# One-hot tiles of an edge count made in 16-bit batches, with passes of 15 tiles and another division among the engines

## The edit

- VectorE makes code tiles five at a time, by comparing two 16-bit tensors. The chunk's codes lie in pairs of equal numbers (`gpair`), so that the innermost two elements of each operand are neighbours. The ring holds 15 tiles, and a pass of the loop is 15 chunks in three batches.
- VectorE makes the first 234 local tiles, 26 to an instruction and 126 columns wide, in the same paired form; ScalarE makes the other 96 in groups of four. GpSimd makes none; it writes the column numbers of each window (`wide`).
- The bounds of a window are packed into one word, and the words of all windows are loaded ahead of the first window.
- ScalarE's sums for the normalisation of x stand between the copies of the windows, not ahead of them.

```diff
-STRIDE = 8
+STRIDE = 15
+PART = 5
 PAD = STRIDE - 1
-SPARE = STRIDE
-FRONT = 75
-SHARE = 5
+FRONT = 234
+FRONT_PART = 26
+SHARE = 4
+WIDE = P + 1
...
-        self.ends = sb("ends", [SUPERS, 2, SUB * P], I32)
-        self.f = sb("codes", [SUPERS, 4, SUB * P], F32)
-        self.gcol = sb("gcol", [P, CHUNKS + PAD + SPARE], F32)
-        self.lcol = sb("lcol", [P, CHUNKS + PAD + SPARE], F32)
-        self.iota = sb("iota", [P, W], I16)
-        self.local_hot = sb("local_hot", [P, CHUNKS + PAD + SPARE, P], BF16)
+        with ExitStack() as early:
+            self.ends = early.enter_context(nc.sbuf_tensor("ends", [SUPERS, 2, SUB * P], I32))
+            self.f = early.enter_context(nc.sbuf_tensor("codes", [SUPERS, 4, SUB * P], F32))
+            self.marks = early.enter_context(nc.sbuf_tensor("marks", [SUPERS, 3, WINDOWS], F32))
+            self.meets = early.enter_context(nc.sbuf_tensor("meets", [SUPERS, 2, SUB, WINDOWS], F32))
+            self.line = early.enter_context(nc.sbuf_tensor("line", [1, 6, WINDOWS], F32))
+        self.code_hot = sb("code_hot", [P, STRIDE, W], BF16)
+        self.gpair = sb("gpair", [P, CHUNKS + PAD, 2], I16)
+        self.lpair = sb("lpair", [P, CHUNKS, 2], I16)
+        self.lcol = sb("lcol", [P, CHUNKS], F32)
+        self.near = sb("near", [P, WIDE], I16)
+        self.wide = sb("wide", [P, 3, W], I16)
+        self.local_hot = sb("local_hot", [P, CHUNKS + PAD, WIDE], BF16)
         self.counts = sb("counts", [P, 3, T, W // T], F32)
-        self.square = sb("square", [P, 2, P], F32)
-        self.code_hot = sb("code_hot", [P, STRIDE, W], BF16)
+        self.square = sb("square", [P, 2, SHARE, P], BF16)
         self.zeros = sb("zeros", [P, P], BF16)
-        self.marks = sb("marks", [SUPERS, 3, WINDOWS], F32)
-        self.meets = sb("meets", [SUPERS, 2, SUB, WINDOWS], F32)
         self.few = sb("few", [128, 18], F32)
-        self.line = sb("line", [1, 6, WINDOWS], F32)
-        self.bounds = sb("bounds", [1, 2, WINDOWS], I32)
+        self.bounds = sb("bounds", [1, WINDOWS], I32)
...
-            nc.gpsimd.iota(m.iota[:], [[1, W]], base=0, channel_multiplier=0).then_inc(iota, 1)
-            nc.gpsimd.memset(m.gcol[:, CHUNKS:], -1.0).then_inc(iota, 1)
-            nc.gpsimd.memset(m.lcol[:, CHUNKS:], -1.0).then_inc(iota, 1)
+            nc.gpsimd.iota(m.near[:], [[1, WIDE]], base=0, channel_multiplier=0).then_inc(iota, 1)
+            nc.gpsimd.memset(m.gpair[:, CHUNKS:, :], -1).then_inc(iota, 1)
+            nc.gpsimd.memset(m.local_hot[:, CHUNKS:, :], 0.0).then_inc(iota, 1)
...
+        @block.scalar
+        def _(act):
+            for k in range(3):
+                act.wait_ge(turned, k + 1)
+                nc.scalar.activation(m.lcol[:].rearrange("p (s j) -> p s j", j=SUB)[:, :, k], c.ps[0:P, k, 0:SUPERS], ACT.Copy).then_inc(locals_out, 1)
...
-            for k in range(6):
-                to = (m.lcol if k < 3 else m.gcol)[:, 0:CHUNKS].rearrange("p (s j) -> p s j", j=SUB)
-                link(nc.vector.tensor_copy(to[:, :, k % 3], c.ps[0:P, k, 0:SUPERS]))
+            for k in (3, 4, 5, 0, 1, 2):
+                if k < 3:
+                    v.wait_ge(locals_out, k + 1)
+                to = (m.lpair if k < 3 else m.gpair)[:, 0:CHUNKS, :].rearrange("p (s j) x -> p s j x", j=SUB)
+                link(nc.vector.tensor_copy(to[:, :, k % 3, :], c.ps[0:P, k, 0:SUPERS].unsqueeze(2).to_broadcast([P, SUPERS, 2])))
...
+            low, high = (m.bounds[:].bitcast(I16).rearrange("p (w h) -> p w h", h=2)[:, :, k] for k in range(2))
+            link(nc.vector.scalar_tensor_tensor(low, first, 32.0, rows, ALU.mult, ALU.add))
             link(nc.vector.tensor_scalar(rows, rows, float(STRIDE), None, ALU.mult))
-            link(nc.vector.tensor_tensor(last, first, rows, ALU.add))
             link(nc.vector.tensor_tensor_scan(before, ones, rows, 0.0, ALU.mult, ALU.add))
-
-
-            link(nc.vector.tensor_tensor(before, before, last, ALU.subtract))
-            link(nc.vector.tensor_scalar(m.bounds[:, 1, :], before, float(CHUNKS), None, ALU.add))
-            link(nc.vector.scalar_tensor_tensor(bases, first, 512.0, last, ALU.mult, ALU.add))
-            link(nc.vector.tensor_copy(m.bounds[:, 0, :], bases))
+            link(nc.vector.tensor_tensor(before, before, rows, ALU.subtract))
+
+
+            link(nc.vector.tensor_tensor(before, before, first, ALU.subtract))
+            link(nc.vector.tensor_scalar(high, before, float(CHUNKS), None, ALU.add))
...
-    def bounds(engine, w):
-        both = engine.value_load(m.bounds[0:1, 0, w:w + 1], min_val=0, max_val=512 * CHUNKS - 1)
-        made = engine.value_load(m.bounds[0:1, 1, w:w + 1], min_val=0, max_val=(CHUNKS + PAD) * (WINDOWS + 1))
-        return (engine.snap(both >> 9).with_bounds(min_val=0, max_val=CHUNKS - 1), engine.snap(both & 511).with_bounds(min_val=1, max_val=CHUNKS + PAD), made)
+    def load_bounds(engine):
+        return [engine.value_load(m.bounds[0:1, w:w + 1], min_val=32 << 5, max_val=2 ** 31 - 1) for w in range(WINDOWS)]
+
+    def bounds(engine, both):
+
+        first = engine.snap((both >> 5) & 511).with_bounds(min_val=0, max_val=CHUNKS - 1)
+        passes = engine.snap(both & 31)
+        end = engine.snap(first + passes * STRIDE).with_bounds(min_val=1, max_val=CHUNKS + PAD)
+        return first, end, engine.snap(both >> 16).with_bounds(min_val=1, max_val=(CHUNKS + PAD) * (WINDOWS + 1))
+
+    def pairs(ap, count, width):
+        return ap.rearrange("p (c x) -> p c x", x=2).unsqueeze(1).to_broadcast([P, count, width // 2, 2])
 
     with nc.Block() as block:
         @block.gpsimd
         def _(pool):
-
-            for k in range(FRONT, CHUNKS + PAD):
-                if k % SHARE:
-                    nc.gpsimd.tensor_scalar(m.local_hot[:, k, :], m.iota[:, 0:P], m.lcol[:, k:k + 1], None,
-                                            ALU.is_equal).then_inc(local_pool, 2 if k % SHARE == 1 else 1)
+            for w in range(WINDOWS):
+                if w >= 3:
+
+                    pool.wait_ge(window_done, w - 2)
+                nc.gpsimd.iota(m.wide[:, w % 3, :], [[1, W]], base=W * w, channel_multiplier=0).then_inc(numbered, 1)
 
         @block.vector
         def _(v):
-            for k in range(0, FRONT, FRONT // 3):
-                to = m.local_hot[:, k:k + FRONT // 3, :]
-                nc.vector.tensor_tensor(to, m.iota[:, 0:P].unsqueeze(1).to_broadcast([P, FRONT // 3, P]),
-                                        m.lcol[:, k:k + FRONT // 3].unsqueeze(2).to_broadcast([P, FRONT // 3, P]),
+            for k in range(0, FRONT, FRONT_PART):
+                to = m.local_hot[:, k:k + FRONT_PART, :].rearrange("p n (c x) -> p n c x", x=2)
+                nc.vector.tensor_tensor(to, pairs(m.near[:], FRONT_PART, WIDE),
+                                        m.lpair[:, k:k + FRONT_PART, :].unsqueeze(2).to_broadcast([P, FRONT_PART, WIDE // 2, 2]),
                                         ALU.is_equal).then_inc(fronted, 1)
+            loaded = load_bounds(v)
             for w in range(WINDOWS):
-                first, end, made = bounds(v, w)
+                first, end, made = bounds(v, loaded[w])
+                v.wait_ge(numbered, w + 1)
+
+                def codes(r):
+                    for k in range(0, STRIDE, PART):
+
+                        v.wait_ge(used, made + r + (k + PART))
+                        to = m.code_hot[:, k:k + PART, :].rearrange("p n (c x) -> p n c x", x=2)
+                        nc.vector.tensor_tensor(to, pairs(m.wide[:, w % 3, :], PART, W),
+                                                m.gpair[:, bass.ds(r + k, PART), :].unsqueeze(2).to_broadcast([P, PART, W // 2, 2]),
+                                                ALU.is_equal).then_inc(hot, PART)
+
                 with v.Fori(first, end, STRIDE) as r:
-                    for j in range(STRIDE):
-
-                        v.wait_ge(used, made + r + (j + 1))
-
-                        nc.vector.tensor_scalar(m.code_hot[:, j, :], m.iota[:], m.gcol[:, bass.ds(r + j, 1)],
-                                                float(-W * w), ALU.subtract, ALU.is_equal).then_inc(hot, 1)
+                    codes(v.snap(r).with_bounds(min_val=0, max_val=CHUNKS - 1))
                 if w == NORMAL_AT:
                     v.wait_ge(moments, 2 * T + 2)
                     nc.vector.reciprocal(inverse, squares).then_inc(inverted, 1)
...
         def _(pe):
             pe.sem_inc(used, STRIDE + CHUNKS)
             pe.sem_inc(hot, CHUNKS)
-            pe.sem_inc(local_pool, FRONT)
             pe.sem_inc(local_act, FRONT)
-            pe.wait_ge(fronted, 3)
+            loaded = load_bounds(pe)
+            pe.wait_ge(fronted, FRONT // FRONT_PART)
             for w in range(WINDOWS):
-                first, end, made = bounds(pe, w)
+                first, end, made = bounds(pe, loaded[w])
                 if w >= 8:
 
                     pe.wait_ge(window_free, w - 7)
```

(77 more changed lines are left out.)

## The program it belongs to

```python
neigh = jax.ops.segment_sum(h[src], dst, num_segments=n) * inv_deg
...
agg = jax.ops.segment_sum(vals[:, None] * x[col], row, num_segments=N)
```

## Baseline

| | us |
|---|---|
| median of 3 runs | 1695.27 |
| lowest and highest | 1692.2 and 1697.3 |
| the profiled execution | 1687.05 |
| its span in the trace | 1685.3 |
| TensorE busy in the span | 1498.8 |
| VectorE busy in the span | 826.9 |
| ScalarE busy in the span | 558.5 |
| GpSimd busy in the span | 460.4 |

### Its profile

One profiled execution on the slowest core, in us unless ns is written; L12 is line 12 of the kernel. 1 busy time (PEld: TensorE's weight loads), 2 busy tenths in 40 slices (PEclk: granted clock), 3 DMA queues, 4 the chain that ended last, 5 costly groups with the idle time before them and its releaser, 6 DMA issues. The chain is left out here.

```text
span 1685.3 us, 21034 instructions
## 1 busy us (share of the span) xinstructions
PE 1498.8 (89%) x7032; PEld 1204.6 (71%) x7032; DVE 826.9 (49%) x1538; ACT 558.5 (33%) x1078; POOL 460.4 (27%) x451
## 2 busy tenths in 40 slices
PE   3777789889999996996898898999998999979996
PEld 1433588769999775774676675689887878658775
DVE  7888555473322236225546542254445244365564
ACT  5820221421211101443555552423332323244431
POOL 6998000311110101233112210221210500026464
PEclk9999999999999998996999999999999999989998
DMA  2132300320000003107130002411000100023667
GB/s 69 30 60 40 97 26 1 117 83 25 26 32 0 1 0 98 40 1 181 44 127 12 25 1 51 112 36 39 26 0 7 53 26 0 2 87 87 206 105 160
DMA packets 88681, 89.90 MB, mean 53 GB/s; under 512 B 47159, under 2 KB 59321, under 8 KB 88458
## 3 DMA queue, kind: packets, MB, share of 16 engines
q1 hardware_dynamic: 81222, 80.42, 16.8%
q0 software_dynamic: 7360, 8.17, 3.0%
HBM read 53.84 MB, written 30.77 MB: 50 GB/s over the span
## 5 line engine op out<-in xcount | busy, mean ns | idle before, releaser
L1709 PE MATMUL ps<-mix_split,mix_hid 128*125 128x512 f32 (+1 forms) x780 | 186.5, 397 | 4.5 <-DVE routed_y L2496 4.5
L1709 PE MATMUL ps<-graph_w,graph_xt 128*125 128x512 f32 x720 | 176.5, 403 | 10.6 <-issue 6.1
L1709 PEld LDWEIGHTS ps<-mix_split,mix_hid 128*125 128x125 f32 (+1 forms) x780 | 145.4, 187 | 40.6 <-DVE routed_y L2496 5.8
L1709 PEld LDWEIGHTS ps<-graph_w,graph_xt 128*125 128x125 f32 x720 | 135.9, 190 | 45.1 <-issue 6.3
L1709 PE MATMUL ps<-mix_y,mix_split 128*128 128x416 f32 (+1 forms) x792 | 152.9, 352 | 1.2 <-ACT routed_spare L2368 1.2
L1709 PEld LDWEIGHTS ps<-mix_y,mix_split 128*128 128x128 f32 x792 | 148.2, 188 | 4.2 <-ACT routed_spare L2368 1.6
L242 POOL TENSOR_SCALAR local_hot<-iota,lcol 125x125 bf16<-125x125 int16 x209 | 145.1, 714 | 13.8 <-POOLq L126 13.8
L259 DVE TENSOR_SCALAR code_hot<-iota,gcol 125x500 bf16<-125x500 int16 x400 | 129.1, 391 | 26.7 <-PE ps L286 24.8
L1517 PE MATMUL ps<-attention_probs,attention_v 125*128 125x250 f32 (+3 forms) x352 | 131.5, 457 | 0.5
L286 PE MATMUL ps<-code_hot,local_hot 125*125 125x500 bf16 x400 | 108.0, 412 | 4.8 <-DVE code_hot L259 4.6
L1570 ACT ACTIVATE attention_probs<-ps 125x250 f32<-125x250 f32 (+3 forms) x176 | 74.0, 430 | 97.8 <-PE ps L1503 52.7
(11 more groups left out here) (406 smaller groups left out, 2460.7 us busy)
## 6 DMA issues: line engine op xcount, KB each, us to landing
mix_raw<-in_L_ffn_W SPq DMA_DIRECT2D x16, 512.0 KB
mix_raw<-in_L_ffn_w SPq DMA_DIRECT2D x16, 512.0 KB, 5.1
adj<-counts SPq DMA_DIRECT2D x25, 218.8 KB
adj<-turned_counts SPq DMA_DIRECT2D x1, 5468.8 KB
sorted_rows<-attention_empty SPq DMA_DIRECT2D x10, 521.0 KB
routed_taken<-sorted_rows SPq DMA_DIRECT2D x5, 1042.0 KB, 5.2
turned_counts<-graph_other SPq DMA_DIRECT2D x20, 218.8 KB
first_nat<-in_L_gnn_Ws_neigh SPq DMA_DIRECT2D x3, 1024.0 KB
```

The source lines that it names most:

```text
L1709: ins = nc.tensor.matmul(ps, l, r, start=(k == 0), stop=(k == len(pairs) - 1))
```

## Expected

The prediction took TensorE's windows in the edge count as the bound, at about 4.85 us; -30 us there, +6 for local tiles and +0.5 for the codes stage gave about -23 us, hence 1672 us, range 1660 to 1687.

## Measured

New time over old: 0.9696, so faster.

The changed kernel takes 1643.66 us (1640.89 to 1645.17) against 1696.12 us before in the same comparison; the ratio is 0.9696, with a 95% interval of 0.9672 to 0.9719.

What follows compares the result with a forecast made beforehand.

Steps and rivals of the forecast that it cites:

- That the gain passes whole to the end: Edge count: it runs ahead of everything else, so what it gains should pass whole to the kernel's end.
- The start, 6 us for more local tiles on VectorE: Start of the count: VectorE makes 29,484 elements of local tiles in 15.9 us against 10.2, adding 6 us.
- the rival that the prediction named: VectorE's two-tensor comparison keeps 1.10 ns per element: window 8.25 us, start 32 us, about 1780 us; chance of slower 0.11.
- A window of 4.85 us: TensorE's window in the count falls from 6.06 to about 4.85 us, 30 us less over the stage.
- 15 products at 0.25 us, 3.8 us: TensorE's window: a pass has 15 products instead of 16 at 0.25 us each, so 0.25 us goes.
- The opening product in full, 0.40 us: TensorE's window: the opening product takes 0.40 us and was not among the times taken off.
- 0.5 us left of the gap of 1.33: TensorE's idle 1.33 us before each opening: some 0.8, an estimate, goes when bounds are loaded ahead.
- VectorE's window "4.1 us plus its own short gap": VectorE in the count: a batch of five takes 1.36 us, a window 4.1 us plus a short gap.
- The pace before, 6.06 us a window: Kernel before: TensorE's openings in late windows lie 6.06 us apart, taken as the pace over 25 windows.

## Review

### Why the gain was twice the forecast

**The main cause.** Before the change TensorE's chain set the pace of a window: about 6.1 us for 16 products with a wait at each, an opening product, and 1.33 us without work ahead of the next opening. After it VectorE sets the pace, with three batches of 1.374 us and nothing between them, 4.12 us a window: it was idle 1.8 us in all before its 75 batches. TensorE needs less, 3.52 us in the one window where it ran from a full ring, some 3.7 as a rule (an estimate, with 0.43 us from the opening to the first product). The count went from 155.8 us (first product at 28.34 us, end at 184.18) to 105.4 (34.65 to 140.03), it began 6.3 us later, and the next stage started 44.1 us earlier.

**That the gain passes whole to the end: right.** From the first load of the next stage on, the traced executions take 1496.1 and 1496.5 us.

**The start, 6 us for more local tiles on VectorE: right.** The nine instructions took 16.07 us against 10.15, with 15.9 forecast, and they began 0.9 us later, with 0.5 forecast. The new form's rate came out as taken from the old code tiles: 0.55 ns an element (1.374 us for 2,500) against 0.54. Without the pairs, with the same batches, a batch took 2,756 ns and the kernel 1741.22 us, so the rival that the prediction named, that a comparison of two tensors keeps the old rate of 1.10 ns an element, had the right price for the form without pairs. The Trainium skill ("VectorE: DVE Perf Modes", section "Mode 2×_1P — pack two bf16 into one 32-bit read") says that two neighbouring 16-bit elements of each operand are taken in one cycle; the factor of 1.89 between the two batches agrees.

**A window of 4.85 us: wrong, and this is the step that failed.** The forecast took the old window of 6.06 us, took off one product, the pause between two passes and 0.8 of the idle 1.33 us, and so left TensorE as the limit at 4.85 us. TensorE needs 3.5 to 3.7 us, so that VectorE's 4.12 is the limit. Two terms were too high, and one was about right:

- *15 products at 0.25 us, 3.8 us.* They took 3.34, or 0.22 each. The old figure was read as the time of a product, and it held a wait and a release at each one. With TensorE's waits put back one by one in the changed kernel, 15 products took 3.66 us, a window 4.36, so that VectorE waited for TensorE; the next stage started 6.6 us later, and the kernel took 1653.1 us against 1643.66.
- *The opening product in full, 0.40 us.* About right: the next product starts 0.43 us after it in the late windows, and 0.25 us after it in one early window.
- *0.5 us left of the gap of 1.33.* TensorE's opening now starts as the window before it ends (44.61 against 44.51 + 0.17), so nothing is left. The forecast was right that register loads made the gap, although the row names ScalarE. In the kernel before, TensorE's sequencer loads two registers between the closing product of a window (177.93 us) and the next opening (179.47 us). The rows give the duration in ns and the start in us:

```profile
L232 PEldq TENSOR_LOAD <-bounds x1: 304/304/304, 178.0 to 178.0; - x1
```

```profile
L233 PEldq TENSOR_LOAD <-bounds x1: 306/306/306, 178.6 to 178.6; - x1
```

The kernel before with nothing but its loads packed and moved ahead took 1676.94 us against 1693.82. But that gain can't be added to the rest of the change. With one load put back at each window, the changed kernel took 1645.5 us, 1.8 more, which is within the spread of the runs, and its next stage started 1.3 us later: TensorE's windows then took 3.89 to 4.28 us in the rows read, about VectorE's 4.12. What was worth 17 us where TensorE was the limit is worth little where it isn't. With two loads a window, as before, TensorE would need some 4.5 us (an estimate: 3.89 and another 0.6 from load to load) and be the limit again; no run tried it, so what the packing into one word gave isn't shown.

**VectorE's window "4.1 us plus its own short gap": right but for the gap.** There was none. Batches of five matter by themselves: with one tile an instruction a tile took 0.331 us instead of 0.275. That kernel, with the loads at each window, took 1670.6 us against 1645.5 with batches of five; it also has TensorE wait at each product, which brought TensorE to 5.0 to 5.4 us a window, so not all of the 25 us belong to VectorE.

**The pace before, 6.06 us a window: a little low.** It came from late windows, after GpSimd had finished; over the whole count it was 6.23 us (155.8 / 25), 4.3 us in all. GpSimd's work alone is not the reason: while it worked, twelve of 21 windows took 6.05 to 6.15 us too, and the other nine 6.2 to 7.6. With the 18 us of the window (0.73 x 25), less the 2.4 us by which the changed count exceeds 25 windows of 4.12 us (its first window took 6.4), that is about 20 us, the difference between the 24 us forecast and the 44 in the traces.

**What stays open.** The medians differ by 52.5 us, the traces by 43.7, and in eight traced executions the part behind the count, the same in all, took 1493.5 to 1503.2 us. So the last 8 us lie outside the count. Most of them go with TensorE's clock. The four executions of the changed kernel had a mean granted clock of 0.958 to 0.960 and took 1640.9 to 1645.2 us. Of 21 executions of the kernel before, the six with a clock of 0.958 to 0.960 took 1687.1 to 1691.8 us, some 46 us more, and the twelve with 0.950 to 0.956 took 1692.0 to 1700.5. Why the kernel before was granted less in most executions, and whether the change has a part in that, wasn't settled.

**GpSimd's withdrawal.** It didn't speed the new batches up much: with GpSimd kept at comparisons a batch took 1,529 ns against 1,455. The old tiles had come every 0.32 us while GpSimd worked (5.18 us for 16) and every 0.27 afterwards (2.17 for eight), so that form may have been slowed by it; no run tested that. But a GpSimd that goes on reading tiles stands still under VectorE's new comparisons, and with it what waits in its queue: that kernel took 1699.5 us, since the column numbers came late and VectorE waited for them, 45.9 us in 22 windows.

### What to carry to other kernels

Price an engine's loop by what it does when nothing holds it: the time of a product in the old trace held the semaphore traffic of the old loop, and went from 0.25 to 0.22 us when five products shared one wait. Work out both engines of a pair, and let the larger decide: moving the register loads ahead gained 17 us where the engine that it freed was the limit (two loads a window), and under 2 us once the other had become the limit (one load a window). When a compare has to run at two elements a cycle, look at the innermost two elements of every operand, the broadcast one too.

### What the runs showed of the hardware that was not expected

- GpSimd stands still while VectorE compares two tensors: a comparison of 125 x 116 took 2,847 ns instead of 572, through more than one of VectorE's instructions, and the next one 1.55 us, while VectorE lost only 74 ns in 1,455. The Trainium skill ("SBUF — State Buffer", section "SBUF: two separate sides") says that a VectorE operation with two SBUF inputs and a GpSimd operation that reads SBUF exclude each other for a whole instruction; the stall agrees. GpSimd's writing of column numbers, which reads nothing, kept 543 ns in the changed kernel under VectorE's batches, which agrees too.
- A VectorE instruction of this form has a cost of its own of some 0.07 us beside 0.26 us a tile: 0.331 us for one tile and 1.374 us for five solve to these two numbers.
- A register load takes VectorE's sequencer 0.30 us, and 25 of them take some 16 us; they run beside the comparisons already issued. In the changed kernel they start from 17.6 to 33.0 us, beside 16.07 us of local tiles, and VectorE stands 0.87 us; in the kernel before with the loads moved ahead they start from 16.7 to 32.2 us, beside 10.15 us of local tiles, and VectorE stands 6.59 us.
